# A two-layer transformer kernel on eight cores: transfers in another order, weights staged in the probability buffer, and 64-row score products in layer 1

## The chip, the cores and the metric

The kernel runs as one program on the 8 NeuronCores of one Trainium2 chip, with other batches on each core and no exchange between them. A core has TensorE (PE, matmuls; PEld is its weight load), VectorE (DVE), ScalarE (ACT), GpSimd (POOL) and SyncE (SP, which here only issues transfers). The metric is the device time of the slowest core in microseconds (us). Cores 0 to 3 are on one die, 4 to 7 on the other.

## What is computed

The input is 32 batches of 256 tokens by 128 channels, so each core has 4 batches (0 to 3). Cut to its core:

```python
xn = layernorm(x)
x = x + attention0(xn) + moe(xn)          # 16 heads of 8; scores + slope[h] * (key - query position)
xn = layernorm(x)
x = x + attention1(xn) + (xn @ CB.T) * (SCB / 127) + bias
# moe: a base MLP (128 -> 2 x 352, silu(gate) * up, 352 -> 128) on every token,
# plus the two best of 8 experts for each token, weighted by softmax of their logits
```

## The kernel before

Each engine runs a list of stages written out by hand in `ORDER`. A stage is `kind.layer.batch.number`; each engine runs its own list strictly in order, and semaphores tie the lists together. So an instruction that waits holds up all that stands behind it on its engine.

**Start.** SP loads the inputs `x`, a table `small` in two parts (the identity first, then 386 columns with the router's weights, constants and `CB`), nine MLP weight blocks `w_load` (576 KB each: gate, up and down together), and two blocks of square weights `wsq`. ACT's queue issues `brow` (four rows repeated on 128 partitions, 256 KB), `k_rows` (four 64 KB writes of constants to `scratch`) and `halves`. DVE and POOL normalise each batch (`stats`, `aggr`, `norm`, `xn`), PE transposes it (`xT`).

**Weights.** The MLP products take f16 high and low halves. For each of the nine blocks ACT writes `w_all * 64` to one of two buffers `w_scaled` (`weights`, L561), writes the f16 high half back over the block (`w_high`, L573), and POOL computes the low half (`weights`, L491). ACT's scaling of block n waits for POOL's block n - 2.

**Base MLP and routing.** Tiles 0 to 7 (128 tokens each) go through the base MLP: `gate` (PE) -> `tanh` (ACT) -> `gate_g` (DVE), `up` (PE) -> `gate_u` (DVE), `down` (PE) -> `y` (DVE). The next `gate` waits for `gate_g` of the tile ahead, the next `up` for its `gate_u`. Between them DVE does the routing: `router` (four logits), `route` (top 2), `slots` (about 20 small operations), `inverse` (`x_index`, which token is in which slot) and `experts`. `slots` waits for PE's `ranks`, the gathers wait for `inverse`.

**Expert tiles.** Tiles 8 to 30 are the 23 expert tiles. For each, POOL gathers the tokens (`x_gather`, L530) and copies one expert's weights into one of three `w_tile` buffers (`w_copy`, L521), PE transposes (`xtile`), then gate, up and down as above, ACT evicts, SP stores `y_slots`. Attention work of layer 0 stands between the tiles in every list.

**Attention.** For each layer and batch, q and k (`qk`) are split into f16 parts (`split_qk`), written to DRAM `scratch` and read back as `q_strips` and `k_strips` (`strips`, five DMAs), in which one head takes 32 partitions. `k_strips` has four variants j, each zero outside of the 32 partitions of strip j, so a 128-row product gives one head. A score stage is two matmuls of 256 columns into half of a bank pair. `max` stages (16 a batch) feed DVE's `row_max` reduction (L823); `maxT` transposes the maxima, SP puts them into `q_strips`; `exp` stages (16 a batch) feed ACT's exponential (L603) into `prob`. `pv` multiplies `prob` by V (32-column products in f32), `norm_ctx`, `ctxT` and `out` finish the batch. `max` of one batch runs beside `exp` of the one before. `strips` of batch b + 2 waits for the last `exp` of batch b, whose buffers it takes.

## Time and profile before

| | us |
|---|---|
| median of 3 runs (244.41 to 245.68) | 245.47 |
| the profiled execution | 245.27 |
| its span on the slowest core (core 2) | 243.4 |
| spans of cores 0 to 3 | 242.0 to 243.4 |
| spans of cores 4 to 7 | 233.4 to 238.4 |

All traces below are of core 2. The difference of the execution's time and its span, 1.87 us, lies around the span. Times in rows are microseconds from the span's start unless marked ns. A matmul's end is modelled, so two matmuls of a stream overlap in the rows; the starts are what tells the pace.

### The profile page before, as it was taken

To read this page: it belongs to the slowest core of one execution; us is meant where nothing else is said; L and a number is where in the kernel's file an instruction comes from. 1 tells how busy PE (TensorE), PEld (TensorE's weight loads), DVE (VectorE), ACT (ScalarE), POOL (GpSimd) and SP (SyncE) were. 2 spreads that over 40 slices of the span, in tenths; PEclk is the share of its full clock that TensorE was granted. 3 is DMA by queue.
4 is the path that set the end of the run, shared out by engine and by line. 5 is a ranking of instruction groups with operands and counts; after the bars stand their busy time and mean duration, and the time that the engine had idled before them with its cause. 6 is when DMAs were issued, how large, how long until landed. Compare 5 with 4: busy or idle time off the path is not lost.

```text
span 243.4 us, 5735 instructions; the slowest of 8 cores (233.4 to 243.4 us)
## 1 busy us (share of the span) xinstructions
PE 199.5 (82%) x2098; PEld 143.8 (59%) x2098; DVE 169.3 (70%) x396; ACT 140.0 (57%) x297; POOL 108.5 (45%) x110
## 2 busy tenths in 40 slices
PE   0127696699997988999997889897999899999772
PEld 0026686499976877888775464464555565555331
DVE  5087899859899668846846589697898596692001
ACT  2125768512433547774476369377488487593770
POOL 7246868586886987675106237245310210000000
PEclk9999978759999999999999999999999999999999
DMA  6899931711321421114001313322311322100000
GB/s 132 197 319 324 331 83 56 184 36 23 104 63 34 108 61 42 43 48 133 22 26 34 98 25 96 102 55 66 98 46 30 84 65 55 57 0 4 24 22 22
DMA packets 25627, 20.39 MB, mean 84 GB/s; under 512 B 2576, under 2 KB 23440, under 8 KB 25600
## 3 DMA queue, kind: packets, MB, share of 16 engines
q1 hardware_dynamic: 23488, 16.85, 24.4%
q0 software_dynamic: 1248, 2.56, 4.3%
q10 hardware_dynamic: 864, 0.62, 1.0%
q8 instruction: 17, 0.28, 0.5%
q14 instruction: 10, 0.08, 0.1%
HBM read 13.99 MB, written 6.23 MB: 83 GB/s over the span
## 4 chain that ended last, share of the span: by engine, by line
PE 49%; DVE 15%; issue 8%; DMA 8%; ACT 5%; POOL 5%; SPq 5%; another core or an unknown queue 4%; POOLq 1%; DVEq 0%; ACTq 0%
PE ps_max L963 11%; PE ps_exp L963 9%; PE shared L936 6%; PE ps_gate L928 5%; PE ps_up L928 5%; DMA small<-fields 4%; PE shared L977 4%; ACT prob L603 3%; DMA k_strips<-scratch 3%; SPq L452 3%; DVE row_max L823 2%; POOL w_tile L521 2%; PE shared L1020 2%; DVE gated L829 2%
## 5 line engine op out<-in xcount | busy, mean ns | idle before, releaser
L823 DVE TENSOR_REDUCE row_max<-ps_max 128x2 f32<-128x512 f32 x128 | 81.8, 684 | 12.6 <-PE ps_max L963 12.4
L603 ACT ACTIVATE prob<-ps_exp 128x512 f32<-128x512 f32 x128 | 72.5, 597 | 12.4 <-PE ps_exp L963 7.7
L963 PE MATMUL ps_max<-k_strips,q_strips 128*128 128x256 f16 x256 | 47.5, 277 | 3.8 <-DMA k_strips<-scratch 2.4
L963 PE MATMUL ps_exp<-q_strips,k_strips 128*128 128x256 f16 x256 | 46.4, 274 | 2.8 <-ACT prob L603 2.1
L963 PEld LDWEIGHTS ps_max<-k_strips,q_strips 128*128 128x128 f16 x256 | 19.1, 98 | 20.3 <-DVE row_max L823 12.8
L521 POOL COPY w_tile<-w_all 128x1152 uint32 x23 | 26.2, 1146 | 8.2 <-PE shared L936 3.6
L963 PEld LDWEIGHTS ps_exp<-q_strips,k_strips 128*128 128x128 f16 x256 | 21.7, 98 | 13.0 <-ACT prob L603 9.9
L589 ACT ACTIVATE tanh<-ps_gate 128x384 f32<-128x384 f32 x31 | 15.2, 490 | 24.5 <-PE ps_gate L928 24.1
L545 POOL DMA_INDIRECT early<-y_slots,slot_u x16 | 15.3, 959 | 27.4 <-issue 15.3
L829 DVE SCALAR_TENSOR_TENSOR gated<-tanh,ps_gate 128x384 f32<-128x384 f32 x31 | 17.0, 550 | 13.6 <-ACT tanh L589 12.6
L530 POOL DMA_INDIRECT xt<-x_all,x_index x23 | 22.4, 973 | 7.6 <-PE shared L910 3.6
L977 PE MATMUL shared<-prob,V 128*32 128x256 f32 x416 | 25.2, 382 | 0.0
L936 PE MATMUL shared<-w_tile,a 128*128 128x128 f32 x138 | 20.2, 283 | 1.6 <-DVE a L836 0.9
L936 PEld LDWEIGHTS shared<-w_tile,a 128*128 128x128 f32 x138 | 17.2, 191 | 2.6 <-issue 1.2
L836 DVE SCALAR_TENSOR_TENSOR a<-gated,ps_up 128x384 f32<-128x384 f32 x31 | 17.0, 548 | 1.7 <-PE shared L936 0.4
L977 PEld LDWEIGHTS shared<-prob,V 128*32 128x32 f32 x416 | 12.3, 109 | 9.5 <-issue 2.5
L491 POOL TENSOR_TENSOR w_all<-w_scaled,w_all 128x768 f16<-128x768 f32 x9 | 14.7, 1650 | 5.6 <-ACT w_all L573 5.6
L928 PE MATMUL ps_gate<-xt,w_tile 128*128 128x128 f16 x207 | 15.3, 219 | 1.8 <-DVE gated L829 1.2
L928 PE MATMUL ps_up<-xt,w_tile 128*128 128x128 f16 x207 | 15.3, 219 | 0.3 <-issue 0.2
L502 POOL TENSOR_TENSOR qk<-qk 128x512 f16<-128x512 f32 x8 | 9.3, 1157 | 13.0 <-DVE qk L862 13.0
L928 PEld LDWEIGHTS ps_gate<-xt,w_tile 128*128 128x128 f16 x207 | 12.8, 98 | 3.7 <-POOL w_tile L521 2.9
L928 PEld LDWEIGHTS ps_up<-xt,w_tile 128*128 128x128 f16 x207 | 12.6, 98 | 1.6 <-issue 1.4
(166 smaller groups left out, 278.5 us busy)
## 6 DMA issues: line engine op xcount, KB each, us to landing
w_all<-w_mlp SPq DMA_DIRECT2D x9, 576.0 KB, 11.9
scratch<-qk SPq DMA_DIRECT2D x24, 128.0 KB
q_strips<-scratch SPq DMA_DIRECT2D x8, 256.0 KB, 2.9
k_strips<-scratch SPq DMA_DIRECT2D x32, 64.0 KB, 2.8
y_slots<-y_sb SPq DMA_DIRECT2D x23, 64.0 KB
x_in<-x SPq DMA_DIRECT2D x4, 128.0 KB, 7.2
wsq<-w_sq SPq DMA_DIRECT2D x2, 256.0 KB, 13.6
x_all<-early SPq DMA_DIRECT2D x4, 128.0 KB, 6.6
```

Of the source, the lines that this page charges most:

```text
L521: nc.gpsimd.tensor_copy(w_tile[n % W_SLOTS][:, :].bitcast(u32), w_all[:, 1:MLPS, :][:, bass.ds(expert, 1), :].bitcast(u32).rearrange("p e ...
L530: pool.indirect_dma_start(xt[n % X_SLOTS][:, :], None, x_all, bass.IndirectOffsetOnAxis(x_index[:, k:k + 1], 0)).then_inc(x_gathered[n % X ...
L545: pool.indirect_dma_start(y_choice[b][:, HID * n:HID * (n + 1)], None, y_slots, bass.IndirectOffsetOnAxis(slot_u[:, column:column + 1], 0) ...
L589: nc.scalar.activation(tanh_sb[n % 2][:, :], ps_gate[:, 0:FT * 128], ACT.Tanh, scale=0.5 / GU_SCALE).then_inc(tanh_done.sem, 1)
L603: nc.scalar.activation(prob[:, u, t, j], ps_exp[:, n % 2], ACT.Exp, scale=1.0 / SIGMA).then_inc(exp_used.sem, 1)
L823: nc.vector.tensor_reduce(row_max[p][:, t, PAIRS * j + 2 * u:PAIRS * j + 2 * u + 2], ps_max[:, n % 2], axis=AX.X, op=ALU.max).then_inc(max ...
L829: nc.vector.scalar_tensor_tensor(gated[n % 2][:, :], tanh_sb[n % 2][:, :], 1.0, ps_gate[:, 0:FT * 128], op0=ALU.add, op1=ALU.mult).then_in ...
L836: nc.vector.scalar_tensor_tensor(a32[n % 2][:, :], gated[n % 2][:, :], 0.5 / GU_SCALE ** 2, ps_up[:, 0:FT * 128], op0=ALU.mult, op1=ALU.mu ...
L928: last = nc.tensor.matmul(bank[:, 128 * f:128 * f + 128], weights_of(n, w_half, (side * FT + f) * 128), moving[:, x_half, :], start=(k == ...
L936: last = nc.tensor.matmul(shared[TURN[here]][:, 0:HID], a32[n % 2][:, 128 * f:128 * f + 128], down[:, 128 * f:128 * f + 128], start=(f == ...
L963: last = nc.tensor.matmul(bank[:, n % 2, i, :], stationary, moving, start=True, stop=True)
L977: last = nc.tensor.matmul(bank[32 * c:32 * c + 32, 0:SEQ], V[p][:, pair, ODD * k:ODD * k + 32], prob[:, u, t, j, i, :], start=(t == 0 and ...
```

## The change

Five things change together, and with them the hand-written order of all engines.

1. **Loads.** The MLP blocks are split: `w_load` brings gate and up (384 KB each), three `d_load` bring the down parts of three blocks each (576 KB). `brow` becomes one row of 2 KB, which PE adds to the bias product with a product by ones. `brow`, `halves` and `k_rows` are issued by SP, not ACT; `k_rows` and `slopes` stand behind all weights, and `rows.0` (the store of batch 0's tokens for the gathers) between them.
2. **Staging.** The raw gate and up weights land in `prob` (free until the first exponential), nine places side by side. ACT scales them there, and waits no more for POOL. The first `exp` stage waits for all low halves.
3. **Moves between engines.** The first pass over `wsq` and `CB` goes from DVE to ACT; two DVE operations on `brow` go away.
4. **Normalisation** of batches 1 to 3 takes one `var` and one `rstd` instead of three.
5. **Layer 1 scores.** A product contracts over the 64 partitions that hold strip j (`rows_of`) instead of 128, and `exp` takes its strips in the order 3, 0, 1, 2 (`strip_of`).

```diff
@@ new functions
+def normed_with(l, b):
+    return slice(b, b + 1) if l or b == 0 else slice(1, BATCHES)
+def strip_of(kind, l, n):
+    return (n + EXP_SHIFT) % STRIPS if kind == "exp" and l == 1 else n % STRIPS
+def rows_of(l, j):
+    return slice(HALF * (j // 2), HALF * (j // 2 + 1)) if l == 1 else slice(0, 128)
+        def raw_of(n):
+            return prob.rearrange("p u t j i q -> p (u t j i q)")[:, GU * n:GU * (n + 1)]
@@ SP
-                    sp.dma_start(w_all[:, n, :], w_mlp[n]).then_inc(w_in[n], 16)
+                    sp.dma_start(raw_of(n), w_gu[n]).then_inc(w_in[n], 16)
+                elif kind == "d_load":
+                    sp.dma_start(w_all[:, n:n + DOWNS, GU:ROW], w_down[:, n:n + DOWNS]).then_inc(down_in[n // DOWNS], 16)
@@ POOL
-                    nc.gpsimd.tensor_tensor(split[:, GU:2 * GU], w_scaled[n % SCALED][:, :], split[:, 0:GU], ALU.subtract).then_inc(w_low.sem, 1)
+                    nc.gpsimd.tensor_tensor(split[:, GU:2 * GU], raw_of(n), split[:, 0:GU], ALU.subtract).then_inc(w_low.sem, 1)
@@ ACT
                     act.wait_ge(w_in[n], 16)
-                    if n >= SCALED:
-                        act.wait_ge(w_low.sem, w_low.at("weights", 0, 0, n - SCALED))
-                    nc.scalar.activation(w_scaled[n % SCALED][:, :], w_all[:, n, 0:GU], ACT.Copy, scale=W_SCALE).then_inc(w_times.sem, 1)
...
+                    nc.scalar.activation(raw_of(n), raw_of(n), ACT.Copy, scale=W_SCALE).then_inc(w_times.sem, 1)
+                elif kind == "squares":
+                    act.wait_ge(wsq_in[l], 16)
+                    nc.scalar.activation(wqkv[:, 0, l], wsq[:, 4 * l:4 * l + 3, :], ACT.Copy, scale=W_SCALE).then_inc(squares_high.sem, 1)
...
+                    if (l, b, n) == (0, 0, 0):
+
+                        act.wait_ge(w_low.sem, w_low.total)
@@ PE, max and exp
-                            stationary, moving = q_strips[p][:, g, some], k_strips[p][:, j, g, :]
+                            stationary, moving = q_strips[p][rows, g, some], k_strips[p][rows, j, g, :]
...
-                            stationary, moving = k_strips[p][:, j, g, some], q_strips[p][:, g, :]
+                            stationary, moving = k_strips[p][rows, j, g, some], q_strips[p][rows, g, :]
@@ PE, bias
+                        for i in terms:
+                            last = nc.tensor.matmul(shared[TURN[here]][:, 0:128], ones_one[:, :], row_one[:, 128 * i:128 * (i + 1)], start=False, stop=(i == terms[-1]))
```

What the new lists do is seen at three places. First SP's list at the start; before, with the rest of its loads behind (`brow`, `k_rows` and `halves` were on ACT's queue):

```order
L417 DMA x_in<-x 128x256 x3
L415 DMA small<-fields 128x386
L426 DMA w_all<-w_mlp 128x1152
L419 DMA wsq<-w_sq 128x512
L426 DMA w_all<-w_mlp 128x1152 x8
L419 DMA wsq<-w_sq 128x512
L430 DMA x_all<-early 128x2x256
L424 DMA scratch<-slope_fill 128x2x256 x2
```

and after:

```order
L440 DMA x_in<-x 128x256 x3
L457 DMA prob<-w_gu 128x768
L450 DMA wsq<-w_sq 128x512
L442 DMA row_one<-rows 1x512
L438 DMA small<-fields 128x386
L457 DMA prob<-w_gu 128x768
L459 DMA w_all<-w_down 128x3x384
L457 DMA prob<-w_gu 128x768 x2
L463 DMA x_all<-early 128x2x256
```

The second part of `small` now stands behind the first weight block, not ahead of it, and the token store is ahead of most of the weights.

Second, DVE between `route` and `slots`. Before (from behind `route`'s last operation; `gated` is `gate_g`, `a` is `gate_u`, `acc` is `y`, `more` is the first of `slots`, `e` waits for ACT's exponential `e2`):

```order
L829 SCALAR_TENSOR_TENSOR gated<-tanh,ps_gate 128x384
L844 TENSOR_TENSOR acc<-shared,acc 128x128
L836 SCALAR_TENSOR_TENSOR a_0<-gated,ps_up 128x384
L815 TENSOR_SCALAR den<-e 128x8
L816 RECIPROCAL w_choice<-den 128x8
L817 TENSOR_TENSOR w_choice<-e,w_choice 128x8
L844 TENSOR_TENSOR acc<-shared,acc 128x128
L829 SCALAR_TENSOR_TENSOR gated<-tanh,ps_gate 128x384
L862 CAST qk_1<-qk_1 128x512
L836 SCALAR_TENSOR_TENSOR a_1<-gated,ps_up 128x384
L844 TENSOR_TENSOR acc<-shared,acc 128x128
L774 TENSOR_TENSOR more<-shared,small 128x64
```

and after, from the same place:

```order
L856 SCALAR_TENSOR_TENSOR gated<-tanh,ps_gate 128x384
L889 CAST qk_0<-qk_0 128x512
L863 SCALAR_TENSOR_TENSOR a_1<-gated,ps_up 128x384
L801 TENSOR_TENSOR more<-shared,small 128x64
```

Before, eleven operations stand between the two; now three, two of which (the cast of batch 0 and the `gate_u` behind it) stood ahead of `route` before. On ACT, `e2` moved behind all nine weight blocks.

Third, PE around the last `down` of the expert tiles (`shared<-w_tile`). Before:

```order
L977 MATMUL shared<-prob,V 32x256 x16
L963 MATMUL ps_exp<-q_strips,k_strips 128x256 x2
L963 MATMUL ps_max<-k_strips,q_strips 128x256 x2
L963 MATMUL ps_exp<-q_strips,k_strips 128x256 x2
L963 MATMUL ps_max<-k_strips,q_strips 128x256 x2
L928 MATMUL ps_up<-xt_0,w_tile 128x128 x9
L963 MATMUL ps_exp<-q_strips,k_strips 128x256 x2
L936 MATMUL shared<-w_tile,a_1 128x128 x3
L963 MATMUL ps_exp<-q_strips,k_strips 128x256 x4
L936 MATMUL shared<-w_tile,a_0 128x128 x3
```

and after:

```order
L955 MATMUL ps_gate<-xt_0,w_tile 128x128 x9
L955 MATMUL ps_up<-xt_0,w_tile 128x128 x9
L965 MATMUL shared<-w_tile,a_1 128x128 x3
L993 MATMUL ps_max<-k_strips,q_strips 128x256 x2
L1070 MATMUL ps_gate<-small,row_max 16x128 x2
L993 MATMUL ps_max<-k_strips,q_strips 128x256 x2
L965 MATMUL ps_up<-w_tile,a_0 128x128 x3
L993 MATMUL ps_max<-k_strips,q_strips 128x256 x2
L1007 MATMUL ps_gate<-prob,V 32x256 x16
```

All 16 `exp` stages of batch 1 and all four `pv` stages of batch 0 now come behind the last `down`; before, 7 of these `exp` stages and two of these `pv` stages were ahead of it, and so were 9 instead of 4 `max` stages of batch 2.

## Rows read from the trace of the kernel before

**Rows 1.** The page: span, and busy time of each engine (share) x instructions.

```profile
span 243.4 us, 5735 instructions; the slowest of 8 cores (233.4 to 243.4 us)
PE 199.5 (82%) x2098; PEld 143.8 (59%) x2098; DVE 169.3 (70%) x396; ACT 140.0 (57%) x297; POOL 108.5 (45%) x110
```

**Rows 2.** Windows of 20 us: window, PE, PEld, DVE, ACT, POOL, granted clock, DMA share, GB/s.

```profile
40.00:60.00 20.00, 16.64 (x157) 14.69 (x158) 15.95 (x46) 8.27 (x16) 14.95 (x13) 0.74 0.35 87
80.00:100.00 20.00, 18.26 (x221) 16.25 (x218) 14.57 (x26) 12.30 (x30) 16.47 (x16) 1.00 0.26 68
```

**Rows 3.** The chain that ended last, at the start: start us, us, what.

```profile
3.19 10.63 DMA small<-fields
```

**Rows 4.** Timeline up to the first expert tile: start, us, engine, line, what [idle before].

```profile
12.62 1.08 DVE L724 BATCH_NORM_STATS2 stats<-x_in 128x6 f32<-128x128 f32 x4 [6.02 <-DMA x_in<-x]
...
22.02 1.17 PE L928 MATMUL ps_gate<-x,w_all 128*128 128x128 f16 x9
...
40.80 0.21 DVE L774 TENSOR_TENSOR more<-shared,small 128x64 f32<-128x64 f32 x1
...
44.90 2.28 DVE L800 TENSOR_TENSOR lane_hot<-ps_max,slot_lane 128x2048 f16<-128x2048 f32 x1
...
49.77 1.15 POOL L530 DMA_INDIRECT xt<-x_all,x_index  x1 [0.18 <-POOL w_all L491]
...
57.80 0.66 PE L928 MATMUL ps_gate<-xt,w_tile 128*128 128x128 f16 x9
```

**Rows 5.** DMA issues: what, queue, count, KB each, median us to landing.

```profile
brow<-b_row ACTq DMA_DIRECT2D x1, 256.0 KB, 3.3
...
small<-fields SPq DMA_DIRECT2D x1, 193.0 KB, 10.6
```

**Rows 6.** The tile w_all to 60 us: count, ns min/median/max, first and last start.

```profile
L561 ACT ACTIVATE w_scaled<-w_all x9: 826/842/855, 15.5 to 45.3; 128x768 f32<-128x768 f32 x9
L573 ACT ACTIVATE w_all<-w_scaled x9: 834/842/875, 16.4 to 47.0; 128x768 f16<-128x768 f32 x9
L491 POOL TENSOR_TENSOR w_all<-w_scaled,w_all x9: 1634/1646/1691, 17.3 to 48.0; 128x768 f16<-128x768 f32 x9
```

**Rows 7.** The tile w_tile, same columns: the expert tiles.

```profile
L936 PE MATMUL shared<-w_tile,a x138: 275/275/377, 61.9 to 124.9; 128*128 128x128 f32 x138
L521 POOL COPY w_tile<-w_all x23: 1135/1147/1159, 53.4 to 115.1; 128x1152 uint32 x23
```

**Rows 8.** The chain among the expert tiles: what a stage takes of PE.

```profile
81.80 0.22 PE ps_max L963 x2
82.02 0.50 PE ps_gate L928 x9
...
83.02 0.11 PE shared L910 x2
83.13 0.72 PE shared L936 x6
```

**Rows 9.** Timeline of PE in layer 1, a loop of max and exp, then pv.

```profile
184.12 0.39 PE L963 MATMUL ps_max<-k_strips,q_strips 128*128 128x256 f16 x2
184.35 0.38 PE L963 MATMUL ps_exp<-q_strips,k_strips 128*128 128x256 f16 x2
184.72 0.39 PE L963 MATMUL ps_max<-k_strips,q_strips 128*128 128x256 f16 x2
...
187.05 1.93 PE L977 MATMUL shared<-prob,V 128*32 128x256 f32 x32
188.92 0.39 PE L1033 MATMUL shared<-small,row_max 128*16 128x128 f32 x2
```

**Rows 10.** Groups of 140 to 225 us: count | busy, mean ns | idle before, releasers.

```profile
L823 DVE TENSOR_REDUCE row_max<-ps_max 128x2 f32<-128x512 f32 x80 | 50.0, 683 | 6.4 <-PE ps_max L963 6.2
...
L963 PEld LDWEIGHTS ps_max<-k_strips,q_strips 128*128 128x128 f16 x160 | 10.9, 97 | 17.7 <-DVE row_max L823 11.2 <-DMA k_strips<-scratch 3.0 <-issue 2.5
```

**Rows 11.** Timeline of PE: the transpose of the maxima of batch 2.

```profile
133.85 0.38 PE L1033 MATMUL ps_gate<-small,row_max 128*16 128x128 f32 x2 [1.14 <-issue]
```

More of the change, by code:

```diff
@@ L129 @@
-        out.1.3.0
+        pads.0.0.0 stats.0.0.0 aggr.0.0.0 norm.0.0.0 stats.0.1.0 aggr.0.1.0 xn.0.0.0 stats.0.3.0 stats.0.2.0 aggr.0.3.0 aggr.0.2.0 norm.0.1.0 xn.0.3.0
+        consts.0.0.0 router.0.0.0 xn.0.2.0 xn.0.1.0 router.0.3.0 slope_parts.0.0.0 router.0.2.0 gate_g.0.0.0 squares.0.0.0 gate_u.0.0.0 router.0.1.0
+        bias.0.0.0 gate_g.0.0.1 route.0.0.0 gate_g.0.0.2 split_qk.0.0.0 gate_u.0.0.1 slots.0.0.0 experts.0.0.0 gate_u.0.0.2 y.0.0.0 gate_g.0.0.3
+        mix_weights.0.0.0 inverse.0.0.0 split_qk.0.1.0 y.0.0.1 gate_g.0.0.4 squares.1.0.0 y.0.0.2 gate_u.0.0.3 split_qk.0.2.0 gate_g.0.0.5 gate_u.0.0.4
@@ L130 @@
+        norm_ctx.1.3.0 ctx_n.1.3.0 out.1.3.0
     """,
     "pe": """
[L132 to L134 removed]
@@ L219, in before, with build @@
         return self.done[kind, l, b, n] - self.own[kind, l, b, n]
-def build(nc, x, w_mlp, w_sq, fields, b_row, k_rows, halves, out):
+def build(nc, x, w_gu, w_down, w_sq, fields, rows, k_rows, halves, out):
     f32, f16, u32 = mybir.dt.float32, mybir.dt.float16, mybir.dt.uint32
```

296 lines of the change are left out of this document (152 added, 144 removed).

## The prediction

> **What bounds the kernel now.** I read the page first, then windows, then the chain of waits and the timeline for the stretches that the windows set apart. The page [rows 1] names no single engine: PE is busy 82% of the span, DVE 70%. The windows show why: the stretches differ. From 40 to 60 us PE's granted clock is 0.74, a mixture of 1.2 and 2.4 GHz after a start with gaps; from 80 to 100 us it is 1.00 and PE is busy 18.3 of 20 us [rows 2]. So there are four stages, each with its own bound.
>
> 1. *Start, to 57.80 us.* The chain begins with 10.63 us of waiting for the second part of `small` [rows 3]. DVE waits 6.02 us for the input batches and goes on at 12.62, the first `gate` starts at 22.02, `slots` at 40.80, the first gather at 49.77, the first expert `gate` at 57.80 [rows 4]. The reader should see one chain: loads, routing on DVE, gather. The weights run beside it, nearly as long: POOL's last low half starts at 48.0 and takes 1.65 [rows 6].
> 2. *Expert tiles, 57.80 to 125.2.* The last `down` product starts at 124.9 and takes 0.28 [rows 7]. That is 67.4 us for 23 tiles, near what PE needs (below).
> 3. *Rest of layer 0, to the maxima of batch 2 at 133.85* [rows 11].
> 4. *Attention, the last 109.5 us of the span.* In its loops a new `max` pair starts every 0.60 us (184.12, 184.72), though PE issues the `exp` pair 0.23 behind it and could start the next pair 0.2 later [rows 9]. Releaser there is DVE: PE's weight load waited 11.2 us in all for `row_max`, while `row_max` waited 6.2 for PE [rows 10]. The loop belongs to DVE; only between loops is PE what others wait for.
>
> **Part 1, the loads.** Ahead of the second `small` stood four inputs and the identity, 0.58 MB, and ACT's queue brought 0.61 MB more at the same time (`brow`, 256 KB, four `k_rows` of 64, `halves`, 96); it landed 10.6 us after its issue [rows 5]. Now `brow` is 2 KB and `k_rows` and `halves` come later, but the first weight block and `wsq` (0.64 MB) are ahead. So in bytes little changes for `small`; in need much: the inputs are no longer behind 0.6 MB of small rows. I take x at 8 instead of 12.6, `small` and the first weights between 9 and 12, value 10.5. Lower bound: 5 us earlier than 13.8. Upper bound: no gain, since one queue now carries all. Middle, since fewer rows are ahead.
>
> **Part 2, staging.** With rows of 0.84, 0.84 and 1.65 us [rows 6], nine blocks are 15.1 us of ACT and 14.9 of POOL. They took from 15.5 to 49.6, since ACT stood in its list behind `tanh` stages whose gates waited, and behind POOL's buffer. I add what now stands in ACT's list from 9.0 on, at these rows and at about 0.4 for each 256-column pass and 0.5 for each `tanh`: 15.1 for the weights, 4.2 for rows and `xT`, 2.0 for four `tanh`, 2.8 for three `qk`, 0.5 for `squares`, 1.5 of waits for the first gates: 26 us, so `e2` at 35. POOL: 14.9, plus six 0.7 us passes, four `start` of 0.73 and one `split_qk` of 1.16, 23.2 us from 10.7, ending at 33.9 if never short of work and 1.7 behind ACT's last high half at 34, at 35.7.
>
> **Part 3, routing.** The last logit needs `xT.1`, which ACT reaches at about 18.4, and a router product of 1.0; I get 20.6. `gate_g`, `route` (2.6) and three operations with their waits for `tanh` put `slots` at 26 instead of 40.80. It runs 6.4 us (40.80 to 44.90 + 2.28 [rows 4]), `experts` 0.6, four operations, and `inverse` waits for `e2` at 35: this is the wait that the new order adds, with all base tiles' `gate_g` queued behind it. `x_index` is ready at 36.4, the first gather starts at 36.5 instead of 49.77, 13.3 earlier. Base tiles 4 to 7 are then late: four rounds of `gate`, `tanh`, `gate_g` at 2.2 to 2.4 us from 36.5 give the first expert `gate` at 45.5 instead of 57.80: **12.3 us gained**. If `e2` hid behind DVE's work the start would be at 43; if the `tanh` stages hold ACT as now, at 49. Range 9 to 15. The one `rstd` instead of three (about 1.2 us) and the two DVE passes of up to 1.6 us over `CB` that are gone are inside these sums.
>
> **Part 4, the expert tiles.** A tile is 0.50 + 0.50 + 0.72 + 0.11 us of PE, a `max` or `exp` stage 0.22 [rows 8]. Between the first expert `gate` and the last `down` PE had 23 gates and ups, 25 downs, 21 transposes, 60 score stages, two `pv` stages (half of 1.93 each [rows 9]) and 0.5 of other transposes: 59.0 us of 67.4, so 8.4 idle. The new list has 24 downs, 52 score stages, no `pv`, one `qk` and two `v` (1.4): 56.1 us. With the same idle time 64.5: **2.9 gained**. Bounds: POOL's copies came every 2.8 us (53.4 to 115.1 over 22 steps [rows 7]); at that pace 62 us from the first copy, so no more than 3 us further; and 2 us longer if the attention work no longer fills gaps.
>
> **Part 5, behind the tiles.** What left the tiles comes back here. From 125.2 to 133.85 is 8.65 us. Now 16 `exp` and 12 `max` stages (6.2 us of PE), four `pv` stages (3.9) and about 3.3 of transposes, `out`, `v` and one more `pv` stage: 13.4 on PE, against 12 x 0.60 + 3 on DVE. I take 13.5: **4.85 lost**. Bounds 3 and 8.
>
> **Part 6, 64 rows.** In the loops PE is idle 0.60 - 0.44 = 0.16 us a pair and DVE sets the pace, so a shorter product gains nothing there. What it can shorten is the first few stages after each `pv`, where PE is waited for: 6.2 us of `row_max` waits in four periods [rows 10], most of it `pv` and strips. I take 1 of them: **1.0 gained**. From below: `pv` to `maxT` shows what a change of the array's shape costs: the first matmul behind starts 0.06 before the modelled end of the last, where in the loop it starts 0.15 before [rows 9], so about 0.1 us. Where `exp` of layer 0 (128 rows) alternates with `max` of layer 1 (64), 16 pairs pay it twice, 3.2 us, less 16 x 0.16 of slack: 0.6 lost. If each pair in all four periods paid it, 64 x (0.2 - 0.16) = 2.6 lost. Range 3 gained to 3 lost.
>
> The Trainium skill (TensorEngine Tiling (Array Packing), Key Properties) says that changing the tiling mode drains TensorE; by that rule the mixed period pays, and the trace agrees for the change of columns, with 0.1 us. Its table of theoretical speedup gives up to twofold for a contraction of 64, which would take a pair of stages from 0.44 to 0.22 of PE; the sum would stay as it is, since DVE's 0.60 remains.
>
> Layer 1 and the tail otherwise hold the same stages; their shifts (`v`, `out` and halves of `pv` moved into the loops) I cost at 0, between 2 gained and 2 lost.
>
> **Sum.** -12.3 - 2.9 + 4.85 - 1.0 = -11.35. The profiled execution took 245.27, so 233.9; the median of the runs is 0.2 above that execution: **234.1 us**, 4.6% faster.
>
> **Rivals.** *The whole start reaches the end* (chance 0.16). If DVE's 0.60 a stage sets the stretch behind the tiles, 12 x 0.60 + 3 = 10.2, and `e2` is hidden, the sum is -14.8 - 2.9 + 1.6 - 2 = -18: 227. For it: DVE is the bound in the loops. Against: `pv` of batch 0 must run before the first `exp` may overwrite `prob`.
>
> *The start is not gained* (0.16). ACT's list has nine scalings and nine passes among `tanh` stages; if a `tanh` for a late gate holds weights as before, POOL's last low half comes near 44 and all copies wait for it, so 4 to 5 us of gain, minus what part 5 loses: 243 to 246. For it: the idle stretches of ACT in the first 50 us were in-order waits, and the list is still in order. Against: routing needs only three of these waits.
>
> *Weight loads come out of hiding* (0.10). A weight load takes 97 ns [rows 10] and is now under the matmul ahead. If a half-height load can't go under a half-height product, a pair of stages costs PE 0.44 + 4 x 0.097 = 0.83 instead of DVE's 0.60: 64 pairs x 0.23 = 15 us lost, 249. It decides from 0.34 us a pair on (0.16 of slack and 11.35 / 64). Nothing in the trace shows such a load; the rows show all of them hidden at 128 rows.
>
> *The change doesn't do what it says*, that the 64-row products never run side by side, is inside the forecast, since I give them 1 us.
>
> **Chances.** Forecast, 229.5 to 241: 0.58. The rivals as above: 0.16, 0.16, 0.10; of the second one 0.07 lie under 244.2, 0.07 within 0.5% and 0.02 above. Under 0.5% (1.2 us) this kernel's runs don't tell a change from none. Faster 0.81, same 0.07, slower 0.12. The range leaves out half of the fast rival and the slow one: 227.5 to 243.
>
> **What would show it.** First `slots` operation near 26, first gather near 36.5 with `inverse` waiting for ACT's `e2`; first expert `gate` between 43 and 49; last `down` near 110; `maxT` of batch 2 near 123.5; loops of layer 1 still at 0.60 us with `row_max` the releaser; granted clock above 0.74 in the stretch before the tiles. Wrong if `small` lands after 13, if the copies wait for low halves behind 40, or if a `max` pair in layer 1 starts every 0.7 us or more.

## The result, and the profile after

| | before | after |
|---|---|---|
| median of 10 runs | 245.41 us (243.25 to 249.75) | 249.58 us (248.88 to 254.45) |
| ratio after to before | | 1.0184, 95% interval 1.0149 to 1.0219 |
| the profiled execution | 245.27 | 247.9 |
| its span, slowest core | 243.4 (core 2) | 246.1 (core 1) |

The change makes the kernel **1.8% slower**. The forecast was 234.1 us, with a range up to 243.0; it missed in size and in sign. Some executions fall into a slower state, with one die at a lower granted clock; the ratios, the intervals and the medians of the variants leave them out, though all of `shift2` and the profiled ones of `late_squares` and `inv12` were such. The page of the kernel after, beside [rows 1]:

```profile
span 246.1 us, 5742 instructions; the slowest of 8 cores (234.8 to 246.1 us)
PE 207.6 (84%) x2106; PEld 140.1 (57%) x2106; DVE 166.4 (68%) x390; ACT 139.5 (57%) x300; POOL 107.6 (44%) x108
```

PE is busy 8.1 us more, with eight more instructions. The windows tell where. Same columns as [rows 2]; the rows from 180 us on are of 5 us, three of those in which the clock is low, and the last row is of the kernel before (core 2):

```profile
40.00:60.00 20.00, 17.92 (x196) 16.30 (x196) 14.26 (x31) 5.46 (x14) 12.34 (x12) 0.90 0.36 76
...
185.00:190.00 5.00, 5.00 (x59) 1.99 (x60) 2.60 (x10) 1.55 (x5) 1.43 (x2) 0.77 0.43 113
200.00:205.00 5.00, 4.72 (x36) 1.66 (x40) 3.43 (x7) 2.05 (x5) 0.00 (x0) 0.59 0.33 93
...
230.00:235.00 5.00, 5.00 (x40) 1.97 (x32) 0.00 (x0) 2.53 (x6) 0.00 (x0) 0.50 0.02 3
...
200.00:220.00 20.00, 19.92 (x197) 10.77 (x199) 15.56 (x29) 15.16 (x29) 0.00 (x0) 1.00 0.12 35
```

Before, the clock was 1.00 from 180 to 220 us and 0.98 behind. Now, in layer 1, it falls as low as 0.50, which is 1.2 GHz for the whole 5 us. The timeline of PE at such a place, with the same stages as [rows 9]:

```profile
183.83 0.39 PE L993 MATMUL ps_max<-k_strips,q_strips 64*128 64x256 f16 x1
183.84 0.39 PE L993 MATMUL ps_exp<-q_strips,k_strips 64*128 64x256 f16 x1
...
185.39 1.93 PE L1007 MATMUL ps_gate<-prob,V 128*32 128x256 f32 x16
...
187.57 1.07 PE L1007 MATMUL ps_gate<-prob,V 128*32 128x256 f32 x16
```

Two things are to be seen. The 64-row products do run side by side (183.83 and 183.84). And 16 products of `pv` take 1.93 us, where 32 took 1.93 in [rows 9]: the half clock, between two loops, where no `row_max` of DVE sets the pace. At 187.57 the clock is back and 16 products take 1.07.

The start, in the timeline (several engines, beside [rows 4]):

```profile
27.63 0.21 DVE L801 TENSOR_TENSOR more<-shared,small 128x64 f32<-128x64 f32 x1
...
38.36 1.15 POOL L566 DMA_INDIRECT xt<-x_all,x_index  x1 [1.13 <-DVE x_index L838]
39.53 3.31 POOL L557 COPY w_tile<-w_all 128x1152 uint32 x3
...
40.43 2.83 DVE L738 SCALAR_TENSOR_TENSOR wqkv<-wsq,wqkv 128x384 f16<-128x384 f32 x1
...
44.07 1.12 PE L955 MATMUL ps_up<-x,w_all 128*128 128x128 f16 x9 [1.55 <-DVE a L863]
...
49.30 0.67 PE L955 MATMUL ps_gate<-x,w_all 128*128 128x128 f16 x9
...
52.15 0.67 PE L955 MATMUL ps_gate<-xt,w_tile 128*128 128x128 f16 x9
```

`slots` at 27.63 instead of 40.80 and the first gather at 38.36 instead of 49.77 are near the forecast (26 and 36.5). But from the gather to the first expert `gate` it now takes 13.8 us instead of 8.0, so of 11.4 us only 5.65 are left.

Behind the tiles (last `down`, then the third `maxT`, beside [rows 7, 11]):

```profile
116.74 0.91 PE L965 MATMUL ps_up<-w_tile,a 128*128 128x128 f32 x6
...
126.22 0.38 ACT L644 ACTIVATE pv_sb<-ps_gate 128x256 f32<-128x256 f32 x1 [2.42 <-remote]
...
134.64 0.38 PE L1070 MATMUL shared<-small,row_max 128*16 128x128 f32 x2
```

ACT stands idle for 2.42 us ahead of its second eviction of `pv`. The third `maxT` is 0.8 us later than before: nothing of the start is left at this point. So the account of the two spans is: start -5.65; tiles 65.5 instead of 67.4, -1.9; to the third `maxT` 17.0 instead of 8.65, +8.3; from there to the end 111.5 instead of 109.55, +1.9. The sum is +2.7, as the spans say.

### The profile page after: what moved, and what is told of

Same layout as the page of the kernel before. It is cut to its first block, busy times and chain, and to the rows that moved or that the text cites. A ratio compares the mean times of both kernels' runs of the same rounds, so it can differ in the third digit from the quotient of the medians.

```text
span 246.1 us, 5742 instructions; the slowest of 8 cores (234.8 to 246.1 us)
## 1 busy us (share of the span) xinstructions
PE 207.6 (84%) x2106; PEld 140.1 (57%) x2106; DVE 166.4 (68%) x390; ACT 139.5 (57%) x300; POOL 107.6 (44%) x108
## 4 chain that ended last, share of the span: by engine, by line
PE 63%; DVE 19%; issue 5%; DMA 4%; ACT 3%; POOL 2%; SPq 1%; another core or an unknown queue 1%; POOLq 1%; DVEq 0%; ACTq 0%
PE shared L965 9%; DVE row_max L850 8%; PE ps_exp L993 8%; PE ps_max L993 8%; PE ps_gate L955 7%; PE ps_gate L1007 7%; PE ps_up L955 7%; PE shared L1007 3%; DMA x_in<-x 2%; DVE a L863 2%; DMA k_strips<-scratch 2%; ACT prob L637 2%; PE ps_gate L1085 2%; PE shared L1032 1%; POOL w_tile L557 1%
## 5 line engine op out<-in xcount | busy, mean ns | idle before, releaser
L850 DVE TENSOR_REDUCE row_max<-ps_max 128x2 f32<-128x512 f32 x128 | 82.4, 684 | 17.2 <-PE ps_max L993 16.1
L637 ACT ACTIVATE prob<-ps_exp 128x512 f32<-128x512 f32 x128 | 71.2, 597 | 13.0 <-PE ps_exp L993 11.2
L993 PE MATMUL ps_exp<-q_strips,k_strips 128*128 128x256 f16 (+1 forms) x256 | 45.6, 282 | 5.1 <-ACT prob L637 4.1
L993 PE MATMUL ps_max<-k_strips,q_strips 128*128 128x256 f16 (+1 forms) x256 | 46.1, 278 | 1.8 <-DMA k_strips<-scratch 1.2
L993 PEld LDWEIGHTS ps_exp<-q_strips,k_strips 128*128 128x128 f16 (+1 forms) x256 | 17.3, 97 | 22.2 <-ACT prob L637 15.1
L993 PEld LDWEIGHTS ps_max<-k_strips,q_strips 128*128 128x128 f16 (+1 forms) x256 | 18.6, 96 | 15.7 <-DVE row_max L850 7.7
L1007 PE MATMUL ps_gate<-prob,V 128*32 128x256 f32 x288 | 20.8, 425 | 0.0
L965 PEld LDWEIGHTS shared<-w_tile,a 128*128 128x128 f32 x132 | 16.4, 191 | 4.2 <-DVE a L863 2.7
L525 POOL TENSOR_TENSOR w_all<-prob,w_all 128x768 f16<-128x768 f32 x9 | 14.8, 1661 | 1.8 <-ACT w_all L598 1.7
L627 ACT ACTIVATE y_sb<-shared 128x128 f32<-128x128 f32 x22 | 6.1, 279 | 13.2 <-PE shared L965 11.6
```

Source lines behind the costliest of these rows:

```text
L637: nc.scalar.activation(prob[:, u, t, j], ps_exp[:, n % 2], ACT.Exp, scale=1.0 / SIGMA).then_inc(exp_used.sem, 1)
L850: nc.vector.tensor_reduce(row_max[p][:, t, PAIRS * j + 2 * u:PAIRS * j + 2 * u + 2], ps_max[:, n % 2], axis=AX.X, op=ALU.max).then_inc(max ...
L965: last = nc.tensor.matmul(shared[TURN[here]][:, 0:HID], a32[n % 2][:, 128 * f:128 * f + 128], down[:, 128 * f:128 * f + 128], start=(f == ...
L993: last = nc.tensor.matmul(bank[:, n % 2, i, :], stationary, moving, start=True, stop=True)
L1007: last = nc.tensor.matmul(bank[32 * c:32 * c + 32, 0:SEQ], V[p][:, pair, ODD * k:ODD * k + 32], prob[:, u, t, j, i, :], start=(t == 0 and ...
```

## The experiments

For layout, times of stages are medians over the four cores of a die, from the timelines of all eight cores ("die 0 / die 1"). In every program one die ends 4 to 10 us behind the other, not always the same one; it sets the time. All ratios, and the medians beside, are against the kernel before on the same chip, while the stages of "before" are those of the execution above. Where no interval is given, there were too few comparable runs for one.

Part 6 of the forecast, the 64-row products, is point 5 of the change. `rows128` is the changed kernel without it.

| | median of the comparable runs, us (before beside it) | first gather | first expert gate | last down group | third maxT | fifth maxT | last PE start |
|---|---|---|---|---|---|---|---|
| before | 245.41 | 48.2 / 46.4 | 56.3 / 53.1 | 122.8 / 117.4 | 132.4 / 125.8 | 171.9 / 165.7 | 239.4 / 233.4 |
| after | 249.58 (245.41) | 39.1 / 39.5 | 52.4 / 53.1 | 116.8 / 115.1 | 135.2 / 130.8 | 171.5 / 166.1 | 242.4 / 234.8 |
| rows128 | 244.7 (245.4) | 40.6 / 40.1 | 54.4 / 53.4 | 116.3 / 118.2 | 132.0 / 135.8 | 166.9 / 170.9 | 233.0 / 237.3 |
| before64 | 252.8 (245.4) | 47.5 / 47.5 | 54.2 / 55.6 | 118.5 / 122.2 | 126.9 / 131.7 | 164.7 / 171.5 | 238.6 / 246.0 |
| exp64 | 249.7 (245.1) | 39.8 / 39.4 | 54.0 / 53.1 | 118.3 / 115.0 | 136.0 / 130.7 | 171.5 / 165.4 | 243.0 / 235.7 |
| twice64 | 253.6 (245.3) | 40.5 / 38.2 | 51.9 / 49.9 | 113.8 / 114.5 | 129.5 / 132.2 | 167.3 / 170.7 | 238.7 / 243.1 |
| hyb12 | 249.9 (245.1) | 40.4 / 39.7 | 54.1 / 52.3 | 122.4 / 123.5 | 130.8 / 133.1 | 168.0 / 171.7 | 235.6 / 240.4 |
| inv12 | 250.3 (245.3) | 47.7 / 47.8 | 54.6 / 55.9 | 121.1 / 125.6 | 136.8 / 144.8 | 171.0 / 181.0 | 235.9 / 246.1 |
| late_squares | 244.9 (245.1) | 38.5 / 39.4 | 49.7 / 50.7 | 113.8 / 117.8 | 129.5 / 136.4 | 164.0 / 172.2 | 230.4 / 238.9 |
| gather8_late | 243.7 (245.1) | 44.6 / 45.7 | 49.8 / 50.9 | 117.9 / 116.7 | 135.7 / 132.4 | 170.7 / 166.9 | 237.1 / 232.7 |
| short_tiles | 240.5 (245.3) | 40.2 / 40.3 | 53.9 / 54.1 | 112.4 / 115.4 | 128.1 / 133.2 | 162.2 / 168.4 | 227.1 / 234.2 |

### Part 6 undone, and part 6 alone

```diff
 def rows_of(l, j):
-    return slice(HALF * (j // 2), HALF * (j // 2 + 1)) if l == 1 else slice(0, 128)
+    return slice(0, 128)
```

> The changed kernel with all score products of layer 1 over 128 rows again; order, loads and staging stay. Theory A, the 64-row products lower TensorE's granted clock: in the changed kernel it was 0.59 in 200 to 205 us and 0.50 in 230 to 235, and the third maxT to the end took 111.5 us against 109.5 before. Without them the clock stays at 1.00 from the tiles to the end, the tail (last maxT to end) takes 23 instead of 25, and the whole 246 to 247 against 249.6. Rival B, the order of layer 1 (v, out and halves of pv moved) makes PE pause and the clock fall: then the clock falls here too, below 0.8 in some 5 us of the last 60, and the time stays at 249 to 250.

Measured: 244.7 us, ratio 0.9975 (0.9932 to 1.0017), below the 246 to 247 us expected. Windows of the slowest core (5):

```profile
200.00:220.00 20.00, 19.01 (x190) 10.94 (x188) 15.45 (x28) 12.93 (x27) 0.00 (x0) 1.00 0.13 35
220.00:241.00 21.00, 15.44 (x167) 7.95 (x164) 2.41 (x6) 11.90 (x25) 0.00 (x0) 0.94 0.06 20
```

The clock stays at 1.00 to 220 us with the same order of instructions, and with the same shift of the strips in `strip_of`, so neither is the cause. In the ratios the 64-row products cost 1.0184 - 0.9975 = 2.1%, 5 us.

Where these 5 us go can be read stage by stage, since the two programs differ in nothing but the rows. The four `pv` stages of batch 1 of layer 1, first in the kernel after (core 1), then in rows128 (core 5):

```profile
201.88 1.93 PE L1007 MATMUL shared<-prob,V 128*32 128x256 f32 x16
...
204.28 1.93 PE L1007 MATMUL shared<-prob,V 128*32 128x256 f32 x16
...
206.67 2.44 PE L1007 MATMUL ps_up<-prob,V 128*32 128x256 f32 x32
```

```profile
202.55 1.07 PE L1007 MATMUL shared<-prob,V 128*32 128x256 f32 x16
...
203.88 1.07 PE L1007 MATMUL shared<-prob,V 128*32 128x256 f32 x16
...
205.19 1.93 PE L1007 MATMUL ps_up<-prob,V 128*32 128x256 f32 x32
```

From the first to the third row it takes 4.79 us at the half clock and 2.64 at the full one: 2.15 us lost in one place. The same holds from about 157 us to the end, with the list cut into eleven stretches at `exp` stages and each core of the slower die put beside one of rows128's slower die, and so for the quicker ones: the stretches in which the clock is down are 3.4 to 6.3 us longer on seven cores (1.3 on core 4, whose clock is down for the shortest time), and all others together differ by -2.1 to +1.0. So the cost sits where the clock is low.

For the other way round, `strip_of` and `rows_of` were put into the kernel before, with `[rows, ...]` in its score products, and nothing else.

> The kernel before with part 5 of the change alone: 64-row products in layer 1 and the strips of exp shifted by three. Theory A (these products lower the clock): 2 to 4 us slower than before, 247.5 to 249.5, the clock below 0.8 in parts of the last 70 us and 1.00 up to there. Rival B (the order does it): the clock stays at 1.00 and the time within 1 us of 245.4. If they gave what the prediction said, 244.4.

Measured: 252.29 and 253.22 us in the two comparable runs, against 245.4: 7.4 us slower, more than either theory gave. Windows of core 6:

```profile
180.00:200.00 20.00, 17.79 (x181) 8.70 (x181) 16.47 (x35) 14.91 (x31) 3.27 (x4) 1.00 0.25 68
200.00:220.00 20.00, 18.39 (x162) 8.02 (x162) 12.94 (x23) 12.32 (x25) 0.00 (x0) 0.78 0.11 34
220.00:240.00 20.00, 17.80 (x146) 7.49 (x146) 3.56 (x8) 10.62 (x22) 0.00 (x0) 0.71 0.03 11
```

The clock is 0.78 and 0.71 where it was 1.00 and 0.98 with 128 rows. So this part alone slows the old order down too, and it is what makes the change slower.

### What of the 64-row products costs

```diff
-HALF, EXP_SHIFT = 2 * STRIP, 3
+HALF, EXP_SHIFT = 2 * STRIP, 2
```

> The changed kernel with the strips of exp in layer 1 shifted by two instead of three. In the loops exp stage m stands beside max stage m + 2, so both now take the same half of the partitions and never run side by side; all are still 64-row products. Theory A1, the low clock comes with the 64-row products as such, side by side or not: clock below 0.8 in parts of the last 60 us, time 248 to 252. Theory A2, it comes only with products side by side, which leave TensorE idle between pairs: then the clock stays near 1.00 in layer 1 and the time is near that with 128 rows, 244.7.

Measured: 248.95 to 254.71 us in four runs, of which none can be compared with the kernel before; only the clock and the starts are used here. Timeline of PE and two windows, core 7:

```profile
200.66 0.39 PE L993 MATMUL ps_max<-k_strips,q_strips 64*128 64x256 f16 x2
200.89 0.38 PE L993 MATMUL ps_exp<-q_strips,k_strips 64*128 64x256 f16 x2
201.26 0.39 PE L993 MATMUL ps_max<-k_strips,q_strips 64*128 64x256 f16 x2
```

```profile
200.00:210.00 10.00, 9.65 (x94) 3.97 (x93) 5.81 (x10) 5.11 (x11) 0.00 (x0) 0.83 0.20 55
230.00:240.00 10.00, 9.17 (x56) 3.75 (x54) 0.42 (x1) 5.91 (x12) 0.00 (x0) 0.56 0.01 3
```

In the loop the starts are 0.23 and 0.37 apart, as in [rows 9] with 128 rows; nothing runs side by side there, and the clock falls all the same, on the quicker die too (core 3: 0.59 from 220 to 240 us). Running side by side isn't needed for the fall.

```diff
                         for i in (0, 1):
...
+                        if kind == "max" and l == 1:
+                            nc.tensor.matmul(bank[:, n % 2, i, :], stationary, moving, start=True, stop=True)
                         last = nc.tensor.matmul(bank[:, n % 2, i, :], stationary, moving, start=True, stop=True)
```

> The changed kernel (64-row products in layer 1) with every max product of layer 1 issued twice into the same place, the second giving the same result: TensorE has more to do, no product is taller. Theory A3, the granted clock falls because TensorE does less between the reductions: with the doubled products the clock in the last 60 us is higher than in the changed kernel and the time, in spite of 128 more products of 0.1 us, no longer than 250. Theory A4, it is the half-height products as such: the clock is as low or lower and the time 251 or more.

Measured: 253.6 us, ratio 1.0354 (1.0269 to 1.0439). Windows of core 7:

```profile
200.00:220.00 20.00, 19.70 (x205) 11.94 (x201) 14.47 (x25) 12.15 (x25) 0.00 (x0) 1.00 0.14 41
220.00:240.00 20.00, 18.07 (x198) 9.07 (x194) 7.90 (x14) 15.14 (x30) 0.00 (x0) 1.00 0.05 16
```

With the same half-height products, only more of them, the clock is back at 1.00. Over the whole span the eight cores have 0.958 to 0.980, as in rows128 (0.961 to 0.977); in the kernel after they have 0.929 to 0.966. So a half-height product as such doesn't hold it down; the fall came where each was issued once. The time doesn't gain by it, against the expectation: the extra products are themselves in the way (fifth `maxT` to the last start 71.4 / 72.4, with 128 rows 66.1 / 66.4).

```diff
-def rows_of(l, j):
-    return slice(HALF * (j // 2), HALF * (j // 2 + 1)) if l == 1 else slice(0, 128)
+def rows_of(kind, l, j):
+    return slice(HALF * (j // 2), HALF * (j // 2 + 1)) if l == 1 and kind == "exp" else slice(0, 128)
...
-                    rows = rows_of(l, j)
+                    rows = rows_of(kind, l, j)
```

> The changed kernel with 64 rows for the exp stages of layer 1 only, the max stages over 128: half of the half-height products are gone, none runs side by side, and each pair changes the height twice. If the clock follows how much of the array is at work over a time, it lies between the two, layer 1 from the fifth maxT on (66.2 us with 128 rows, 68.7 to 70.9 with 64) takes 67 to 69, and the whole 245 to 248. If changes of height have the price of 0.1 us each that the prediction took (bound: 2.6 us lost when each pair pays), the loops go from 0.60 to 0.64 us and it takes 247 or more with the clock at 1.00.

Measured: 249.7 us, ratio 1.019 (1.0116 to 1.0263). Timeline of PE and windows, core 3:

```profile
199.21 0.39 PE L993 MATMUL ps_max<-k_strips,q_strips 128*128 128x256 f16 x2
199.53 0.39 PE L993 MATMUL ps_exp<-q_strips,k_strips 64*128 64x256 f16 x2
199.85 0.39 PE L993 MATMUL ps_max<-k_strips,q_strips 128*128 128x256 f16 x2
```

```profile
200.00:220.00 20.00, 19.66 (x176) 9.41 (x174) 15.58 (x28) 13.27 (x26) 0.00 (x0) 1.00 0.10 28
230.00:247.00 17.00, 11.51 (x104) 5.03 (x104) 1.63 (x4) 8.23 (x17) 0.00 (x0) 0.86 0.05 16
```

Here is a second cost, at full clock. Stages of different height start 0.32 apart, those of one height 0.22: each change of height costs 0.10 us. A pair then takes 0.645 us of PE and PE, not DVE, sets the loop. The weight loads show where the 0.10 us sit. First exp64 (core 3), then the kernel before (core 2), the loads of an `exp` stage:

```profile
199.53 0.11 PEld L993 LDWEIGHTS ps_exp<-q_strips,k_strips 64*128 64x128 f16 x2 [0.21 <-ACT prob L637]
```

```profile
184.84 0.21 PEld L963 LDWEIGHTS ps_exp<-q_strips,k_strips 128*128 128x128 f16 x2
```

With one height (184.84) the first load starts together with the last product of the stage ahead and lies under it. With a change of height (199.53) it starts 0.20 us behind that product's start (199.32), just ahead of its own product: one load, 97 ns [rows 10], is no longer hidden.

From the fifth `maxT` to the last start it takes 71.5 / 70.3 instead of 66.1 / 66.4. Of these 4 to 5 us the three loops explain 48 x 0.045 = 2.2; `pv`, `maxT` and the transposes, all over 128 rows between 64-row stages, change the height too, and the clock is 0.86 in the tail, but no run splits that rest.

`no_mixed` leaves 128 rows to the `max` stages of batch 0 of layer 1 alone:

```diff
+    return slice(HALF * (j // 2), HALF * (j // 2 + 1)) if l == 1 and (kind, b) != ("max", 0) else slice(0, 128)
```

> The changed kernel with the max stages of batch 0 of layer 1 over 128 rows, all others of layer 1 over 64 as in the change, so that no loop alternates between 128 and 64 rows. If the switch has a price, the loop from 157 to 168 goes from 0.645 us a pair back to 0.60, 16 x 0.045 = 0.7 us, and the time to 248.9. If 0.645 comes from something else (the order of that loop), it stays at 249.6. The clock in the last 60 us should fall as in the changed kernel either way.

Measured: 248.06 us, ratio 1.0103 (1.0047 to 1.0158), an interval that overlaps that of the kernel after. The loop of that period, core 7, beside the same one of the kernel after (core 1) in the second fence:

```profile
163.44 0.39 PE L993 MATMUL ps_max<-k_strips,q_strips 128*128 128x256 f16 x2
163.67 0.38 PE L993 MATMUL ps_exp<-q_strips,k_strips 128*128 128x256 f16 x2
164.04 0.39 PE L993 MATMUL ps_max<-k_strips,q_strips 128*128 128x256 f16 x2
```

```profile
162.00 0.39 PE L993 MATMUL ps_max<-k_strips,q_strips 64*128 64x256 f16 x2
162.32 0.39 PE L993 MATMUL ps_exp<-q_strips,k_strips 128*128 128x256 f16 x2
162.64 0.39 PE L993 MATMUL ps_max<-k_strips,q_strips 64*128 64x256 f16 x2
```

0.645 us a pair goes back to 0.60, as expected. The price of a change of height is shown twice.

### The start

```diff
-ACT  w_high.0.0.8 qk.0.1.0 e2.0.0.0 tanh.0.0.4
+ACT  tanh.0.0.3 e2.0.0.0 weights.0.0.6 ... w_high.0.0.8 qk.0.1.0 tanh.0.0.4
```

> The changed kernel with ACT's e2 put right behind the fourth tanh instead of behind all nine weight blocks, so DVE's inverse no longer waits for it (it waited until 36.70, while slots ended at 34.0 and experts at 35.6). The first gather then starts 1 to 3 us earlier than 38.36. Theory C, TensorE's work sets the time from the first expert gate on: whatever the first expert gate gains without moving PE's work, the third maxT gains too, so 1 to 3 us off, 247 to 248.5. Rival D, low halves of the weights (POOL, until 37.2) set the first copy anyway: the gather moves by less than 1 us and the time stays.

Measured: 251.7 us, ratio 1.0209 (1.0108 to 1.031), not to be told from the kernel after. `e2` ended some 6 us earlier, but the first gather came at 40.5 / 40.0, as in rows128 on the same chip. On every core it starts 0.69 or 1.13 us behind POOL's last low half, with `e2` early or late: the low halves hold it. The wait for `e2`, on which the forecast's 36.5 rested, was worth nothing.

```diff
                 elif kind == "x_gather":
+                    if n == TOKEN_TILES:
+                        pool.wait_ge(a_done.sem, a_done.at("gate_u", 0, 0, 4))
```

> The 128-row version of the changed kernel with POOL's first gather held back until DVE's gate_u of base tile 4, some 6 us (from 40.5 to about 46 or 47), and with it the first three copies behind it. Theory E: the gather, which the change brought 7 us forward, is no longer on the path, base tiles 4 to 7 are; then the first expert gate moves by less than 1.5 us (53.4 to 54.4 by die in the 128-row version) and the time stays at 244 to 246. Theory of the prediction, that the first gather sets the start: the first expert gate comes 5 to 6 us later and the time is 248 to 250.

Measured: 243.07 and 244.26 us in the two comparable runs (245.1 before), too few to rank it. What it was made for is plain in the timelines. With the gather 4 to 5.6 us later than in rows128, the first expert `gate` comes 2.5 to 4.6 us *earlier*. First rows128, core 5, then this one, core 3:

```profile
41.52 4.00 DVE L738 SCALAR_TENSOR_TENSOR wqkv<-wsq,wqkv 128x384 f16<-128x384 f32 x1
...
41.79 3.32 POOL L557 COPY w_tile<-w_all 128x1152 uint32 x3
```

```profile
42.72 0.55 DVE L740 SCALAR_TENSOR_TENSOR wqkv<-wsq,wqkv 128x384 f16<-128x384 f32 x1
...
46.43 1.16 POOL L568 DMA_INDIRECT xt<-x_all,x_index  x1 [5.52 <-DVE a L865]
47.59 3.32 POOL L557 COPY w_tile<-w_all 128x1152 uint32 x3
```

DVE's `squares.1` takes 0.55 us alone and 4.00 beside POOL's three copies, and with copies it ends 0.4 us behind the last of them (45.52 and 45.11; in the kernel after 43.26 and 42.84). The Trainium skill (SBUF — State Buffer, Terms) says that VectorE and GpSimd share a pair of ports which one of them holds for a whole instruction while the other stands still. The trace agrees: 3.4 us of standing still, though DVE's row begins 0.27 us ahead of the first copy's, and it got its turn only behind the third copy, not between two of them. `gate_u` of base tile 3 is queued behind, and PE behind that. So the new order brought the copies forward onto an operation of DVE that base tiles 4 to 7 had to wait for.

The kernel after itself shows the price with the gather left where it is. On its cores 2 and 7 `squares.1` ran just ahead of the copies:

```profile
39.04 0.55 DVE L738 SCALAR_TENSOR_TENSOR wqkv<-wsq,wqkv 128x384 f16<-128x384 f32 x1
```

This is core 7. There it is 9.1 us from the first gather to the first expert `gate` (38.20 to 47.34) and on core 2 9.6, but 13.6 to 13.8 on the other six. In rows128 it is 9.7 on core 7, where `squares.1` took 0.55, and 13.6 to 14.5 on the others. The collision costs some 4 us on the cores where it happens.

`late_squares` moves these stages out of the start of the 128-row version:

```diff
-ACT  tanh.0.0.4 squares.1.0.0 tanh.0.0.5
-DVE  gate_g.0.0.4 squares.1.0.0 y.0.0.2 ... y.0.0.3 bias.1.0.0 gate_u.0.0.5
-PE   down.0.0.2 bias.1.0.0 gate.0.0.5
+ACT  tanh.0.0.9 squares.1.0.0 ... tanh.0.0.14 dense_w.0.0.0
+DVE  gate_u.0.0.9 squares.1.0.0 ... gate_u.0.0.11 bias.1.0.0 ... gate_u.0.0.14 dense_w.0.0.0
+PE   up.0.0.11 bias.1.0.0
```

> The 128-row version of the changed kernel with the layer 1 weights prepared later: ACT's and DVE's squares.1 behind tile 9, bias.1 and dense_w behind tiles 11 and 14. In the changed kernel DVE's squares.1 took 2.83 us beside POOL's copies, and gate_u of base tile 3 stood behind it (TensorE idle 1.55 us), and the six products of bias.1 took 1.2 us. Theory E, base tiles 4 to 7 set the first expert gate, and these stages stand in their chain: it comes 2.5 to 4 us earlier (in the 128-row run 54.6 on core 0), the stages cost about 1.5 us again in the tiles, and the whole is 1 to 2 us faster, 243 to 243.7. Rival F, copies and gathers set it: no change at the first expert gate.

Measured: 244.9 us, ratio 0.9958 (0.9906 to 1.001); the gain of 1 to 2 us that was expected isn't shown. The first expert `gate` came 2.7 to 4.7 us earlier, as expected. In the profiled execution, the longest of the ten, 2.6 us of it reach the end on the quicker die, and none on the slower one: the last `down` is only 0.4 us earlier there and the third `maxT` 0.6 later.
`base_first` has on top of it:

```diff
-DVE  slots.0.0.0 experts.0.0.0 ... gate_g.0.0.3
-PE   down.0.0.0 inverse.0.0.0 up.0.0.3 gate.0.0.4
+DVE  gate_g.0.0.3 slots.0.0.0 experts.0.0.0
+PE   down.0.0.0 gate.0.0.4 inverse.0.0.0 up.0.0.3
```

> The 128-row version with late squares, and base tiles ahead: DVE's gate_g of tile 3 before slots instead of behind experts, TensorE's gate of tile 4 before the products of inverse. The first gather had 10 us of slack to the first expert gate, and base tiles 4 to 7 were late. Theory E: the first gather comes 0.5 us later (39 to 40), the first expert gate 1 to 2 us earlier than in the late squares version (49.7 and 50.7 by die), the whole 244 to 245, since TensorE's work sets the tiles. Rival: base tiles wait for DVE's slots all the same, no change at the first expert gate.

Measured: 244.6 us, ratio 0.9986 (0.9943 to 1.0028), the first expert `gate` at 51.9 / 52.3, later than without. The rival holds, and more: the gate comes later.

### The tiles and behind

```diff
-                        for k, (w_half, x_half) in enumerate(SPLIT):
+                        terms = SPLIT if n < TOKEN_TILES else SPLIT[:2]
+                        for k, (w_half, x_half) in enumerate(terms):
...
-                                                    start=(k == 0), stop=(k == 2))
+                                                    start=(k == 0), stop=(k == len(terms) - 1))
```

> The 128-row version of the changed kernel with less work for TensorE in the expert tiles: gate and up of tiles 8 to 30 leave out the third of their three f16 terms (weights' low half times x's high half), 6 products of 0.055 us instead of 9, so that 46 x 0.167 = 7.7 us of TensorE's time is taken away there and nothing else (the expert part is then computed less exactly). Theory C, TensorE sets the pace of the tiles (busy 25.5 of 26 us from 54 to 80 in the 128-row run): the stretch from the first expert gate to the last down goes from 62 to 65 us down to 56 to 59, and the whole to 238 or 239. Rival, the chain gather, copy, gate, tanh, gate_g, up, down or POOL's copies (22 steps of 2.8 us) set it: the stretch shortens by less than 3 us, 242 to 245.

This version leaves out one of three terms, so its result is less exact. Measured: 240.31 and 240.76 us in the two comparable runs, against 245.3. From the first expert `gate` to the last `down` group it took 58.5 / 61.3 instead of 61.9 / 64.8: 3.4 of the 7.7 us taken from PE came back. Windows of core 0, rows128 first:

```profile
54.00:80.00 26.00, 25.52 (x315) 23.05 (x314) 21.66 (x41) 11.77 (x32) 21.31 (x21) 1.00 0.44 102
```

```profile
54.00:80.00 26.00, 24.44 (x261) 20.03 (x259) 21.46 (x40) 14.58 (x39) 23.39 (x23) 1.00 0.33 83
```

So neither theory holds alone: PE is the first limit of the tiles (98% busy), but with 7.7 us less work only half of it comes back. By its busy time (23.39 of 26 us) POOL is the next one; no run tests that. A second limit of this kind would also explain why a start that comes 3 us sooner doesn't pass through on one die.

The hybrids cross the two starts with the two lists behind expert tile 12. `hyb12` is the 128-row version with the lists and banks of the kernel before from `gate.0.0.12` (PE), `tanh.0.0.12`, `gate_g.0.0.12`, `w_copy.0.0.14` and `y.0.0.10` on; `inv12` is the kernel before with the new lists from there on.

> The 128-row version of the changed kernel up to about expert tile 12 (loads, staging, order of the start), and from there on all five lists in the order of the kernel before, with its banks. Theory C, TensorE's work sets the time from the first expert gate on, whatever the order: the last maxT and the end come as in the 128-row version within 1 us, 244 to 245.5. Rival G, the new order of the tiles and behind them wastes what the start gains (17.2 us from the last down to the third maxT instead of 8.65): then this takes the start's gain to the end, 3 to 5 us faster, 240 to 242.

> The kernel before (its loads, staging, 128 rows) in its own order up to about expert tile 12, and from there on all five lists in the order of the change, with its banks. The mirror of the hybrid with the new start and the old rest, which took 249.9, where new start and new rest took 244.7 and old and old 246. If start and rest add up, the new rest gives 5.2 and the new start costs 3.8: 241. If the new rest only helps behind the new start (each order was made for its own start), it takes 246 to 249.

Measured: 249.9 (1.0189, 1.0098 to 1.028) and 250.3 (1.0211, 1.0154 to 1.0268), while old with old is 1 and new with new 0.9975. Both are slower than any theory written down for them. Both mixtures lose 2%: start and rest don't add up, and the theory that the new order behind the tiles wastes the start's gain falls with `hyb12`. What the seam between two orders costs by itself isn't shown.

```diff
+                    if (b, n) == (0, 0):
+                        pool.wait_ge(exp_used.sem, exp_used.at("exp", 0, 1, 5))
```

> The 128-row version of the changed kernel with POOL's four gathers of expert outputs for batch 0 held back until exp stage 5 of batch 1, some 4 us later. In the changed kernel cores 0 to 3 show ACT idle for 2.1 to 2.4 us at the second eviction of pv of batch 0 with nothing that the trace shows to wait for, while these gathers run and an instruction transfer is in flight; cores 4 to 7 show 0.4. Theory H, the gathers delay the loading of ACT's code: the idle time goes to 0.5 or less on all cores and the time to 243.5, less what the later gathers cost. Rival: the idle time stays where it is, whatever POOL does, time 244.7 to 246.

Measured: 247.4 us, ratio 1.0098 (1.0052 to 1.0145). ACT's idle time without a visible cause is gone at `pv`. On cores 5 and 7 3.6 us stand at an `exp` instead, on cores 4 and 6 nothing does. So later gathers move the wait on two cores and end it on two, and whether they cause it isn't shown. The run is 3 us slower than rows128, measured on another chip. What ACT waits for there stays open: a packet of an instruction queue is in flight in this stretch, and in the kernel after and seven of its variants only cores of the slower die show the wait. The kernel before has it too, smaller and at `exp` stages: on core 2 0.88 us at 134.5 and 1.50 at 153.4.

## Why the prediction was wrong, step by step

- **Parts 1 and 2, loads and staging**, held: the second part of `small` was there at about 11.0 (10.5 said), `e2` ran at 34.23 (35), the last low half ended at 37.2 (35.7).
- **Part 3, routing.** `slots` 27.63 (26), first gather 38.36 (36.5): right. **Mis-sized** is the last term, four rounds of base tiles "at 2.2 to 2.4 us from 36.5" to a first expert `gate` at 45.5. It came at 52.15: 5.65 us gained instead of 12.3. From the `gate` of tile 4 at 37.18 to that of tile 7 at 49.30 a round took 4.0 us, since `squares.1` stood still beside the copies, `bias.1` took 1.2 us of PE, and PE ran part of it at 1.2 GHz (the nine products of a `gate` took 1.16 us at 37.18 and 1.13 at 46.37, at 49.30 0.67). The forecast took the gather for the path; gather8_late shows that it was not, and cores 2 and 7 of the kernel after show what `squares.1` cost. It also measured its gain against core 2, whose first expert `gate` at 57.80 was late: the medians before were 56.3 / 53.1, and on the chip of rows128 55.6 on the slower die with the old start against 53.4 with the new one, 2.2 us.
- **Part 4, tiles**: -1.9 (-2.9 said), within its bounds.
- **Part 5, behind the tiles**: +8.3 (+4.85 said, bound 8). 2.4 of it is ACT's idle time, of which the forecast had no row. The rest isn't loss: `pv` and `v` stages moved ahead of the third `maxT`. From the first expert `gate` to the third `maxT` PE was busy 75.46 us instead of 70.40; and behind it, with 128 rows, it takes 101.0 / 101.5 instead of 107.0 / 107.6. The forecast set those later stages to 0; they were worth 6 us, nearly what part 5 costs.
- **Part 6, 64 rows**: -1.0 said, bounds 3 either way; measured +5 in the new order and +7 in the old. This is the step that failed and turned the sign. The forecast counted only PE's time and the change of shape. The latter was right, 0.10 us a change, also where the mixed loop pays it (0.645 us a pair; 0.6 us forecast, 16 x 0.045 = 0.7 measured). And the loops of 64-row stages alone kept their 0.60 us. What it put at nothing is the granted clock: at 1.2 GHz a `pv` between the loops takes 1.93 us for 16 products instead of 1.07, and the stretches with the low clock hold the whole loss.
- The rivals: "weight loads come out of hiding" gave 249, near the time, and that is luck: it wanted four loads a pair in all loops, which would have left 0.60 us. A load does come out, but only one at each change of height (199.53 above), so only in the mixed loop and around `pv`. "The start is not gained" came true by half, by another mechanism than the staging. The rival that was missing is that of the clock, though [rows 2] had it at 0.74 in one stretch and 1.00 in another.

The sum with what was measured, on the slower die of rows128 and of before: start 53.4 instead of 56.3, -2.9; to the third `maxT` 82.4 instead of 76.1, +6.3; from there to the last start 101.5 instead of 107.0, -5.5: -2.1 from order and loads in the profiled executions, -0.6 in the ratio; and +5 from the 64 rows. rows128 (ratio 0.9975) and late_squares (0.9958) are the best of the versions that leave nothing out and have an interval; both beat the kernel after by some 2%, and neither can be told from the kernel before.
